# First tokens routed inside the last Mamba piece, preparation steps dealt out over other slots

**Profiler page.** One profiled execution on the slowest core, in us unless ns is written; L12 is line 12 of the kernel. 1 busy time (PEld: TensorE's weight loads), 2 busy tenths in 40 slices (PEclk: granted clock), 3 DMA queues, 4 the chain that ended last, 5 costly groups with the idle time before them and its releaser, 6 DMA issues.

```text
span 3388.8 us, 61209 instructions
## 1 busy us (share of the span) xinstructions
PE 3137.3 (93%) x20928; PEld 2608.6 (77%) x21120; DVE 2347.9 (69%) x5097; ACT 1830.4 (54%) x3156; POOL 1886.3 (56%) x1820
## 2 busy tenths in 40 slices
PE   5889998999999899999999999999499999999999
PEld 3666776777777677677777767777499999999999
DVE  4667777777877877778777787777465555555554
ACT  3656665666666666666666666665343333333332
POOL 2667665676666567676566767666643333233333
PEclk7999999999999999999999999999799999999999
DMA  2223222322222232222223222322300000000000
GB/s 81 77 76 88 83 72 69 93 74 80 71 89 81 66 90 76 69 87 83 73 74 93 71 67 81 90 77 75 127 8 14 8 8 14 8 14 8 10 12 7
DMA packets 204374, 206.99 MB, mean 61 GB/s; under 512 B 21760, under 2 KB 160704, under 8 KB 203296
## 3 DMA queue, kind: packets, MB, share of 16 engines
q1 hardware_dynamic: 204064, 202.95, 20.1%
HBM read 187.69 MB, written 15.20 MB: 60 GB/s over the span
## 4 chain that ended last, share of the span: by engine, by line
PE 66%; DVE 18%; issue 7%; POOL 5%; ACT 3%; SPq 0%; DMA 0%; DVEq 0%; another core or an unknown queue 0%; ACTq 0%; POOLq 0%
PE bank L612 7%; PE bank L454 7%; PE bank L774 6%; PE bank L775 6%; PE bank L776 6%; PE bank L456 6%; PE bank L455 6%; PE bank L575 5%; DVE x_t L1293 5%; PE bank L595 4%; PE bank L556 3%; PE bank L526 2%; PE bank L540 2%; PE bank L813 1%; DVE state L1265 1%
## 5 line engine op out<-in xcount | busy, mean ns | idle before, releaser
L1293 DVE SCALAR_TENSOR_TENSOR x_t<-bank,cw,x_t 128x509 f32<-128x509 f32 (+2 forms) x768 | 572.0, 745 | 134.6 <-ACT x_t L932 115.6
L1787 POOL TENSOR_TENSOR hid_lo<-hid,hid_hi 128x256 fp32r<-128x256 f32 x384 | 284.4, 741 | 637.4 <-ACT hid_hi L1069 637.4
L1676 POOL TENSOR_TENSOR z_t<-z_t,x_t 128x512 f32<-128x512 f32 x256 | 332.8, 1300 | 537.8 <-DVE x_t L1276 537.4
L612 PE MATMUL bank<-wout,z_t 128*128 128x256 f32 x2048 | 490.6, 383 | 9.1 <-POOL z_t L1676 9.1
L1079 ACT ACTIVATE hid<-bank 128x256 f32<-128x256 f32 x384 | 147.5, 384 | 595.2 <-PE bank L776 595.0
L612 PEld LDWEIGHTS bank<-wout,z_t 128*128 128x128 f32 x2048 | 387.6, 192 | 99.9 <-issue 32.2
L774 PE MATMUL bank<-h_hi,wgu_hi 128*128 128x256 f32 x1536 | 442.5, 288 | 8.8 <-issue 8.8
L775 PE MATMUL bank<-h_lo,wgu_hi 128*128 128x256 f32 x1536 | 436.8, 284 | 0.2 <-issue 0.2
L776 PE MATMUL bank<-h_hi,wgu_lo 128*128 128x256 f32 x1536 | 435.3, 283 | 0.0
L948 ACT ACTIVATE bank<-bank 128x512 f32<-128x512 f32 x512 | 280.1, 579 | 253.9 <-remote 216.8
L1514 DVE TENSOR_TENSOR hid<-hid,bank 128x256 f32<-128x256 f32 x384 | 161.6, 421 | 354.7 <-PE bank L776 303.8
(11 more groups left out here) (212 smaller groups left out, 7683.0 us busy)
## 6 DMA issues: line engine op xcount, KB each, us to landing
grow<-exp_cs SPq DMA_DIRECT2D x448, 128.0 KB, 3.5
wx_raw<-in_w_in SPq DMA_DIRECT2D x64, 512.0 KB, 4.3
wz_raw<-in_w_in SPq DMA_DIRECT2D x64, 512.0 KB, 4.1
wout<-w_out_norm SPq DMA_DIRECT2D x56, 512.0 KB, 3.3
wgu_raw<-in_wgu SPq DMA_DIRECT2D x4, 1536.0 KB, 14.5
x_ln<-in_x SPq DMA_DIRECT2D x8, 512.0 KB, 5.0
wout<-in_w_out SPq DMA_DIRECT2D x8, 512.0 KB, 3.9
rows_m<-cs_parts SPq DMA_DIRECT2D x256, 6.0 KB
```

Of the source, the lines that this page charges most:

```text
L612: mm = pe.matmul(bacc[c // 2][:, (c % 2) * DM:(c % 2 + 1) * DM], z_t[:, k % 2, i, c * P:(c + 1) * P], wout[:, k % 2, i, :], start=(g == 0 ...
L1293: v.scalar_tensor_tensor(out=at[:, shift:SUP], in0=bp[:, 0:SUP - shift], scalar=cw[:, GT * g + i, HALO - shift:HALO - shift + 1], in1=at[: ...
L1676: pool.tensor_tensor(z_t[:, k % 2, :, at], z_t[:, k % 2, :, at], x_t[:, k % 2, :, at], ALU.mult).then_inc(p_gate, 1)
L1787: pool.tensor_tensor(hid_lo[:, m % HIDS, :], hid[:, m % 3, :], hid_hi[:, m % HIDS, :].bitcast(F32), ALU.subtract).then_inc(ff_lo, 1)
```

**Starting point.**

| | before |
|---|---|
| median of 3 runs | 3387.14 us (3385.35 to 3388.99) |
| profiled execution | 3390.66 us, span 3388.8 us |
| granted TensorE clock, mean | 0.977 |
| TensorE busy | 3137.3 us (93%) |
| VectorE busy | 2347.9 us (69%) |
| ScalarE busy | 1830.4 us (54%) |
| GpSimd busy | 1886.3 us (56%) |
| chain that ended last | PE 66%, DVE 18%, issue 7%, POOL 5%, ACT 3% |

**Computes.**

```python
mod = silu(c) @ wmod                       # sa, ca, ga, sb, cb, gb
h = layernorm(x) * (1 + ca) + sa
zxbcdt = h @ W_in                          # z 4096, x 4096, B 128, C 128, dt 64
xbc = silu(causal_conv1d(xbc, conv_w, 4 taps) + conv_b)
dt = softplus(dt + dt_bias)
y = ssd(x, dt, A, B, C, chunk=128) + D * x # 64 heads of 64, state 128
yg = y * silu(z)
x = x + ga * ((yg * rsqrt(mean(yg * yg) + eps) * norm_w) @ W_out)
h = layernorm(x) * (1 + cb) + sb
probs = softmax(h @ gate_weight.T)         # 32 experts
# the top 8 of them, cut where their cumulated share reaches 0.8, renormalized
for w_gu, w_d, ce in experts:              # all 32, inner size 96, dense
    g, u = split(h @ w_gu.T)
    out += (silu(g) * u) @ w_d.T * ce[:, None]
x = x + gb * out
```

**Patch.** The routing functions move ahead of the stages' loops, and the routing of group 0 is called from the slots of the last piece, with the spare bank `bs` in place of `bank[5]`. `first_done` goes. The first two groups are loaded in slot 2 of the last piece. The weight split of ScalarE waits for the last output projection and the last square; its remainder of `wd` moves from GpSimd to VectorE; `AHEAD`, the number of tiles split before the first expert tile, goes from 8 to 3; GpSimd's root and residual of the last piece come after the first and second remainder. The order of the SBUF tensors changes so that the second stage's small ones don't lie under those in use. In all pieces but the last, steps of the preparation lie in other slots, with GpSimd's `rstd` in slot 2 in place of 4.

```diff
-DVE_STEPS = [... "ag3", "ve", "raw", "abs", "edge", "zz", "b0", "b1", "b2", "den", "rec", "c0", "c1", "c2", "gram", ...]
+DVE_STEPS = [... "ag3", "ve", "edge", "raw", "abs", "b0", "b1", "b2", "zz", "c0", "c1", "c2", "den", "rec", "gram", ...]
...
@@ sync, slot of the last piece
+                    if u == 2 and sc + 1 == NSUP:
+                        sp.wait_ge(*act_pro(NSUP - 1, "bt"))
+                        sp.wait_ge(st_mid, 16)
+                        for r in range(2):
+                            sp.dma_start(x2[:, r], mid_rows[r * TOK:(r + 1) * TOK, :].rearrange("(j p) d -> p j d", p=P)
+                                         ).then_inc((ld_even, ld_odd)[r], 16)
...
+            sp.wait_ge(o_mm, CH * (NIT - 1))
+            sp.wait_ge(a_sq, GT * (NIT - 1))
             sp.dma_start(wd_raw[:, :, :], wd[:, :, :]).then_inc(ld_wd, 16)
+            sp.wait_ge(o_mm, CH * NIT)
+            sp.dma_start(esel[:, :, :], expert_sel).then_inc(ld_esel, 16)
             store_mid(NSUP - 1)
-            sp.wait_ge(first_done, 1)
...
@@ tensor, slot_end (every slot it uses also waits for d_st)
-                now = {8: "ht0", 9: "ht1", 10: "dt", 12: "b", 13: "c", 17: "gram", 18: "cs", 20: "last", 22: "pt0", 24: "pt1",
+                now = {6: "ht0", 8: "ht1", 9: "dt", 10: "b", 12: "c", 16: "gram", 18: "cs", 20: "last", 22: "pt0", 24: "pt1",
                        25: "ct", 26: "bt"}
+                routes = (8, 9, 10, 22)
+                if sc + 1 == NSUP and u in routes:
+                    route_mm(routes.index(u), 0, bs)
@@ tensor, experts
+                if is_first(g):
+                    pe.wait_ge(w_dlo, m + 1)
...
+                    if first and m == 1:
+                        pe.wait_ge(d_ssq, NSUP)
...
-            for e in range(N_PMISC):
-                route_mm(e, 0)
@@ scalar
-                now = {8: ["h0", "hh0"], 9: ["h1", "hh1"], 12: ["ex", "u", "rawb", "tb"], 13: ["rawc", "tc"], 18: ["cs", "hi", "pa0"],
+                now = {6: ["h0", "hh0"], 8: ["h1", "hh1"], 10: ["ex", "u", "rawb", "tb"], 12: ["rawc", "tc"], 18: ["cs", "hi", "pa0"],
...
+                elif u == 12:
+                    route_exp(0)
...
-                    act.wait_ge(first_done, 1)
+                    act.wait_ge(o_mm, CH * NIT)
+                    act.wait_ge(a_sq, GT * NIT)
                     act.wait_ge(ld_gu, 16 * 2 * KD)
                     act.wait_ge(ld_wd, 16)
@@ vector, slot
-                now = {0: ("st0", "st1"), 1: ("st2", "st3"), 2: ("ag0", "ve"), 10: ("raw", "raw"), 11: ("abs", "edge"), 12: ("zz", "zz"),
-                       13: ("b0", "b2"), 14: ("den", "rec"), 15: ("c0", "c2"), 17: ("gram", "floor"), 19: ("r", "r"), 20: ("lg1", "lg1"),
-                       21: ("pa2", "pa2")}
+                now = {0: ("st0", "st1"), 1: ("st2", "ag1"), 2: ("ag2", "ve"), 3: ("edge", "edge"), 9: ("raw", "raw"), 10: ("abs", "abs"),
+                       11: ("b0", "b1"), 12: ("b2", "zz"), 13: ("c0", "c1"), 14: ("c2", "den"), 15: ("rec", "rec"), 16: ("gram", "gram"),
+                       17: ("dt", "floor"), 19: ("r", "r"), 20: ("lg1", "lg1"), 21: ("pa2", "pa2")}
-                if u in (6, 8, 18, 22) and sc > 0:
+                if u in (6, 7, 18, 22) and sc > 0:
...
+                if sc + 1 == NSUP:
+                    if u == 4:
+                        v.memset(pb, -1.0)
+                        route_stats(0, 0)
+                        v.wait_ge(prep, TT)
+                        route_var(0)
+                    elif u == 6:
+                        route_hat(0, 0)
+                    elif u in (8, 9):
+                        route_h(0, 0, u - 8, 0, bs)
+                    elif u == 10:
+                        route_shift(0, bs)
+                    elif u == 13:
+                        route_softmax(0)
+                    elif u == 14:
+                        route_shares(0)
+                    elif u == 15:
+                        route_active(0)
+                    elif u == 17:
+                        route_mark(0)
+                    elif u == 19:
+                        route_parts(0)
+                    elif u == 22:
+                        route_take(0, 0, bs)
...
+            def weights_down_lo(m):
+                v.wait_ge(w_hi, m + 1)
+                v.tensor_tensor(wd_lo[:, m, :], wd_raw[:, m, :], wd_hi[:, m, :].bitcast(F32), ALU.subtract).then_inc(w_dlo, 1)
@@ gpsimd
-                if u == 4 and sc + 1 < NSUP:
+                if u == 2 and sc + 1 < NSUP:
                     pro(sc + 1, "rstd")
...
-                now = {5: ["xh0", "xh1"], 6: ["xh2", "xh3"], 9: ["hl0"], 10: ["hl1"], 16: ["l0", "l1", "l2"]}
+                now = {4: ["xh0", "xh1"], 5: ["xh2", "xh3"], 8: ["hl0"], 9: ["hl1"], 16: ["l0", "l1", "l2"]}
...
+                if sc + 1 == NSUP and u == 5:
+                    rsqrt2(0)
...
             weights_lo(0)
+            root(NSUP - 1)
             weights_lo(1)
-            rsqrt2(0)
+            residual(NSUP - 1)
             for m in range(2, AHEAD):
                 weights_lo(m)
...
-AHEAD = 8
+AHEAD = 3
```

More of the change, by code:

```diff
@@ L49 @@
 PE_STEPS = ["ht0", "ht1", "dt", "b", "c", "gram", "cs", "last", "pt0", "pt1", "ct", "bt"]
-DVE_STEPS = ["st0", "st1", "st2", "st3", "ag0", "ag1", "ag2", "ag3", "ve", "raw", "abs", "edge", "zz", "b0", "b1", "b2",
-             "den", "rec", "c0", "c1", "c2", "gram", "dt", "da", "floor", "r", "lg1", "pa2"]
+DVE_STEPS = ["st0", "st1", "st2", "st3", "ag0", "ag1", "ag2", "ag3", "ve", "edge", "raw", "abs", "b0", "b1", "b2", "zz",
+             "c0", "c1", "c2", "den", "rec", "gram", "dt", "da", "floor", "r", "lg1", "pa2"]
 ACT_STEPS = ["h0", "hh0", "h1", "hh1", "ex", "u", "rawb", "tb", "rawc", "tc", "sb", "sc", "ln", "cs", "hi", "pa0", "lg0", "mid", "pa1",
@@ L91, in sb @@
             return ctx_first.enter_context(nc.sbuf_tensor(name, shape, dt))
+        h32 = sb("h32", [P, KD, SUP])
+        x_ln = sb("x_ln", [P, CH, DM])
+        wbc = sb("wbc", [P, KD, 2 * NSTATE + HEADS])
+        raw_bc = sb("raw_bc", [P, 2, HALO + SUP])
+        b_t = sb("b_t", [P, SUP])
+        d_a = sb("d_a", [P, CH * HEADS])
+        cs = sb("cs", [P, CH * HEADS])
+        cs_hi = sb("cs_hi", [P, CH * HEADS], BF16)
+        cs_r = sb("cs_r", [P, CH * HEADS])
+        cs_mid = sb("cs_mid", [P, CH * HEADS], BF16)
+        stats = sb("stats", [P, CH, 6])
+        mv = sb("mv", [P, CH, 2])
+        veps = sb("veps", [P, CH])
+        rstd = sb("rstd", [P, CH])
         wx_raw = sb("wx_raw", [P, KD, GT * P])
@@ L121, in adaln_mamba_moe @@
         logs = sb("logs", [P, 2, CH * HEADS])
[L122 to L129, removed]
+        xz_t = sb("xz_t", [P, 2, 2, GT, SUP])
+        x_t, z_t = xz_t[:, :, 0], xz_t[:, :, 1]
         state = sb("state", [P, DI])
         wout = sb("wout", [P, 2, GT, DM])
+        c_tt = sb("c_tt", [P, 2, SUP])
         dtx = sb("dtx", [P, 2, GT * P])
@@ L163, in adaln_mamba_moe @@
         head8 = sb("head8", [GP, GH], BF16)
+        x_res = sb("x_res", [P, CH, DM])
         gtmp = dtx_dec[:, :, :].rearrange("p r n -> p (r n)").rearrange("p (b d) -> p b d", b=BATCH)
@@ L172, in adaln_mamba_moe @@
         ctx_first.close()
-        with nc.sbuf_tensor("wgu_raw", [P, KD, 2, FT, P], F32) as wgu_raw, nc.sbuf_tensor("wd_raw", [P, FT, DM], F32) as wd_raw:
-            pass
         sb = whole
[L176 to L180, removed]
         x2 = sb("x2", [P, 2, TT, DM])
         x2_hat = sb("x2_hat", [P, TT, DM])
-        x2_out = sb("x2_out", [P, TT, DM])
         h2 = sb("h2", [P, KD, TOK])
@@ L200, in adaln_mamba_moe @@
         cbr = sb("cbr", [P, TT * EXPERTS])[:, :]
+        with nc.sbuf_tensor("wgu_raw", [P, KD, 2, FT, P], F32) as wgu_raw, nc.sbuf_tensor("wd_raw", [P, FT, DM], F32) as wd_raw:
+            pass
+        wgu_lo = sb("wgu_lo", [P, KD, 2, FT, P], F32R)
+        wd_lo = sb("wd_lo", [P, FT, DM], F32R)
+        wgu_hi = sb("wgu_hi", [P, KD, 2, FT, P], F32R)
+        wd_hi = sb("wd_hi", [P, FT, DM], F32R)
+        esel = sb("esel", [PARTS * EXPERTS, FT, P], BF16)
+        x2_out = sb("x2_out", [P, TT, DM])
+        hid = sb("hid", [P, 3, TOK])
+        hid_hi = sb("hid_hi", [P, HIDS, TOK], F32R)
+        hid_lo = sb("hid_lo", [P, HIDS, TOK], F32R)
         def names(text):
@@ L215, in adaln_mamba_moe @@
             "d_edge d_cv d_dx d_g d_ys d_v d_st d_pro d_ssq d_mid")
-        (p_dec, p_sm, p_gate, p_sq, p_lx, p_lz, p_edge, p_wo, p_pro, p_rms, p_mid, first_done) = names(
-            "p_dec p_sm p_gate p_sq p_lx p_lz p_edge p_wo p_pro p_rms p_mid first_done")
+        (p_dec, p_sm, p_gate, p_sq, p_lx, p_lz, p_edge, p_wo, p_pro, p_rms, p_mid) = names(
+            "p_dec p_sm p_gate p_sq p_lx p_lz p_edge p_wo p_pro p_rms p_mid")
         heads3 = lambda ap: ap.rearrange("p (h d) -> p h d", d=HD)
@@ L239, in heads_bc @@
             return table[:, at:at + GH].unsqueeze(2).to_broadcast([P, GH, HD])
[L241 removed]
```

(223 more changed lines are left out.)

49 lines of the change are left out of this document (1 added, 48 removed).

**Forecast.** It took the kernel to be bound by a serial chain between the stages, then by GpSimd in the first expert group. Terms: 3387 - 35 (gap) - 5 (wd_lo) + 7 (routing) - 3 (preparation) = 3351 us, range 3335 to 3367.

**Effect.** The kernel now needs 1.2% more time.

The changed kernel takes 3428.96 us (median of 4 runs, 3427.05 to 3432.3) against 3386.69 us for the kernel before (median of 4 runs); the ratio is 1.0118, 95% interval 1.0105 to 1.0131. It is 42 us slower. Its profiled execution has a span of 3430.5 us, 41.7 us above that of before (3388.8).

The account below looks back on a forecast made before the run.

Parts of the forecast that it names:

- the redealt preparation: Seven pieces of about 285 us: put at a gain of 3 us in all, its sign unsure.
- 18 us of routing: Last piece: short VectorE operations, each with a wait behind it, ahead of work TensorE needs; cost estimated at 7 us.
- the seam: Between the stages and into the first expert tiles: routing leaves the gap, seventh tile at 2414, 35 us earlier.
- the serial chain between the stages: Last output projection (2382.78 us) to first expert matmul (2426.28): routing goes, so the matmul starts near 2397.
- The weights: Gap between the stages: expert weights land at 2392 to 2395, then one rounding (1.1 us) and one remainder (1.4 us).
- The forecast gain of 40 us in all: Gap and first group: 35 us from taking routing out of the gap, perhaps 5 more from wd_lo on VectorE.
- the first groups: First expert group, held by GpSimd at 2.8 us per tile: seventh tile's routing transposes at 2414 against 2448.74.
- taking `wd_lo` off GpSimd: First group: GpSimd needs 2.1 us per tile instead of 2.8, below later groups' 2.4; perhaps 5 us gained.
- The way to the other side: Routing and preparation slots delay VectorE, 20 us last piece, 4 us in seven others; slower first group; 3396 us; chance 0.02.

**Why the prediction was wrong.**

The prediction was 3351 us, 36 us faster; the kernel became 42 us slower.

**The main cause is the redealt preparation**, the steps that get the next piece ready and that the change deals out over other slots in the first seven pieces. The prediction put it at a gain of 3 us with the sign left open, and gave no working for it. It cost 34.0 us in the profiled execution (30 to 31 us in two others with the same preparation). With the preparation alone put back into its old slots the kernel took 3396.27 us against 3391.67 of the kernel before, and the last piece began at 2129.4 us as before (2129.9), not at 2163.9. The step that failed is to price the move by how busy the pieces are and not by how far apart producer and consumer stand. Each engine runs its slots in order. GpSimd normalizes the tokens in four operations of about 1.2 us, which lay in slots 5 and 6, and TensorE transposed in slot 8. The change has them in slots 4 and 5 and the transposes in slot 6. In slot 5 GpSimd first takes the root for the piece before (1.04 us) and then normalizes the last two tiles (2.44 us), and TensorE waits 3.0 us for them: 17.8 us over six pieces, in place of 6.1 us for another product of GpSimd. With that part alone moved in the kernel before (and with it the second step by which VectorE scales the residual of the piece before), the time rose by 22 us, with the same 17.8 us of waiting and 7.9 us more of waiting for VectorE. Of the rest, some 8 to 12 us, the trace shows ScalarE waiting for |dt| (12.6 us), since `abs` and the exponential now share slot 10 where they had slots 11 and 12; whether this is the cause is open, as it was not run alone. The earlier slots gained no time that any run shows.

**The last piece was mis-sized.** The prediction took it that VectorE had 52 us free there and that 18 us of routing would cost 7. The piece became 18.8 us longer; with the steps from the transposes on taken out again, it fell from 271.7 to 253.8 us. A busy share of 75% is room only if the steps fall into the holes. They are put between the operations of the chunks, each step waits for the one before it, and what TensorE needs comes behind them: its wait for VectorE to scale the carried output (line 1381) in that piece rose from 4.2 to 11.3 us. Besides idling 11 us more, TensorE was busy 246.8 us in place of 238.9, at a granted clock of 0.97 in place of 1.00: it fell to 0.50 three times, behind waits of 2.1 to 2.7 us. The prediction had no such term. So moving these steps there gave back 13.9 us at the seam and took 17.9 us in the piece. The other 12.4 us of the seam's gain (234.7 to 222.3) stayed with these steps behind the piece again, where the piece was 0.9 us longer than before. What brings them was not separated: the earlier load, statistics and normalizing, the weight split that no longer waits for the last residual, or the smaller number of tiles split ahead.

**The seam was right in kind and too large in size.** The prediction expected the serial chain between the stages to go, and it did: the gap from the last output projection to the first expert matmul fell from 43.5 to 17.0 us (14.2 had been forecast). The weights set its end, as forecast, but landed later, 14.3 us after the projection (2449.95 against 2435.62) and not 9 to 12. The forecast gain of 40 us in all was 26.3. The missing part is the first groups: some 11 us were to be gained behind the first expert matmul, and from there to group 3 it took 191.4 us against 191.2. In the first tiles TensorE waited 10.2 us for VectorE's products, up to 4.2 us in one wait, because VectorE has four of the last residual's operations and then the remainders of `wd` ahead of them (one run of 4.64 us at 2456). The prediction counted 5 us for taking `wd_lo` off GpSimd and nothing for putting it on VectorE.

**A term was missing: 15.7 us in the expert loop**, whose work isn't touched. The change makes TensorE's program 29 instructions longer ahead of the loop. In the changed kernel TensorE stops at each turn a second time, 1.4 us, and runs at half clock for some microseconds more. With 32 further places of idle waits ahead of the loop and nothing else, this stop was gone, the loop took 656.4 us as before, and the kernel 3415.22 us, 24 us over its kernel before in place of 42.

**The way to the other side** was an end at 3396 us, with each slot delaying VectorE's order by 4 us in each of seven pieces and by 20 us in the last. It was given 2 chances in 100. The sizes were near: 4.9 us per piece (34.0 / 7) and 18.8 us. The mechanism was right for the last piece; in the others the largest single wait was for GpSimd, which it did not name. The estimate was at hand and was not weighed.

**What to carry to other kernels.**

When steps are redealt between in-order engines, list for each the distance in slots between producer and consumer, before and after: a pair that comes a slot closer can be a stall per piece, as here, whatever the busy shares say. Work moved out of a serial gap into a busy piece is only gained if it costs less there; here short dependent steps cost 17.9 us in the piece and bought 13.9. And after any edit compare an untouched loop's time: if it changed, look for idle time put down to "issue" behind its jump before explaining it by the edit's logic.

**What the runs showed of the hardware.**

TensorE stopped at a fixed place of its program, for nothing that the profile shows. Counted from the loop's first instruction, a matmul as two (weight load and multiply), the second stop comes after 23 instructions in the changed kernel. In the kernel before, whose loop starts 29 places earlier, the same place lies 52 instructions in, and there the trace has one wait of 0.2 us. With the loop 4 places earlier than in the changed kernel (the routing put behind the last piece again) it lies 27 in, and the stop is found there (line 827), at 1.8 us at most. With 32 places of idle waits added it was gone. A stop that moves with the program and not with the work fits a wait for the instructions themselves: behind the jump TensorE gets to the next stretch of code before it has arrived, if that begins shortly behind the loop's start.

The Trainium skill, Runtime: NRT & Kernel Launch, section Instruction fetch mechanics, says that each engine's instruction memory is refilled in blocks of 256 instructions, and that a taken branch breaks the sequential fetch. The traces agree with the second: each jump costs 1.6 to 2.0 us of idle time in the kernel before. That the second stop moves with the program fits the refill by blocks; their size no run here shows. The section calls the crossing of a block's end "mostly hidden". If the second stop is such a crossing, it was not hidden here, shortly behind a jump, and it cost 3.1 us per turn with the low clock that follows.
